# A second buffer of masked keys in a banded attention stage, and another order in four mixture stages

### What does this kernel compute?

```python
# every mixture: x = x + 0.5 * ffn(layernorm(x)), top 2 of 8 experts and one shared expert
logits = xf @ router                      # layer 1: relu(xf @ Wr1 + br1) @ Wr2 + br2
gates = softmax(logits); tg, ti = top_k(gates, 2)
out = shared(xf) + sum over the two experts of weight * expert(xf)

# the band (layer 1), 8 heads of 16
sim = einsum('bhid,bhjd->bhij', qn, kn)   # normalised queries and keys
dist = sqrt(clip(2.0 * (1.0 - sim), 0.0, 4.0))
attn = softmax(where(|i - j| <= 32, -0.5 * dist, -1e9) / 0.5)
attn = attn * gate;  attn = attn / (attn.sum(-1) + 1e-10)
out = einsum('bhij,bhjd->bhid', attn, V)
curv = sigmoid(relu(out @ W1.T + b1) @ W2.T + b2)    # its mean gives the penalty
result = penalty factor * out @ Wo.T + bo
```

### Which lines change?

In the band's last stage `kT` and `qT` get two buffers each, and keys are written two trips ahead; one semaphore counted three times a trip becomes three, one for each writing engine; the orders of ScalarE and VectorE within a trip change. In the mixtures the powers are taken in four parts (blocks 0, 1, 2 to 3, 4 to 7) instead of three, VectorE makes statistics and normalises in another order, and in the first kind (gated) TensorE's transposes of block j + 3 come last in a trip.

```diff
 # gated mixture, GpSimd (the other kind: the same parts, the last ahead of the scatters)
-            dispatch.pool_rstd(pool, 1, 4, 1)
+            dispatch.pool_rstd(pool, 1, 2, 1)
+            dispatch.pool_rstd(pool, 2, 4, 2)
             dispatch.pool_bias(pool)
...
-                if j == 0:
-                    dispatch.pool_rstd(pool, 4, 8, 2)
+                if j == 1:
+                    dispatch.pool_rstd(pool, 4, 8, 3)
 # gated mixture, TensorE
                     dispatch.pe_logits(pe, j + 2)
-                if j + 3 < TRIPS:
-                    dispatch.pe_transpose(pe, j + 3)
                 if j:
                     below(j - 1)
                 if j + 1 < TRIPS:
                     dispatch.pe_positions(pe, j + 1)
+                if j + 3 < TRIPS:
+                    dispatch.pe_transpose(pe, j + 3)
 # gated mixture, ScalarE
             dispatch.act_second_rows(act, 0)
+            parts(1)
             dispatch.act_exp(act, 0)
-            parts(1)
 # gated mixture, VectorE
             dispatch.dve_normalise(dve, 0, 1)
+            dispatch.dve_normalise(dve, 1, 2)
             dispatch.dve_stats(dve, 2)
             dispatch.dve_stats(dve, 3)
-            dispatch.dve_normalise(dve, 1, 2)
             dispatch.dve_shift(dve, 0)
+            dispatch.dve_stats(dve, 4)
             dispatch.dve_top2(dve, 0)
...
-            for j in range(4, TRIPS):
+            for j in range(5, TRIPS):
                 dispatch.dve_stats(dve, j)
...
+                if j == 1:
+                    dispatch.dve_normalise(dve, 4, 4)
...
-                if j == 0:
-                    dispatch.dve_normalise(dve, 4, 3)
 # the other mixture, TensorE
-                above(j, 1)
                 if j + 2 < TRIPS:
                     dispatch.pe_logits(pe, j + 2)
+                above(j, 1)
 # the other mixture, VectorE
             dispatch.dve_normalise(dve, 0, 1)
-            dispatch.dve_stats(dve, 2)
-            dispatch.dve_stats(dve, 3)
             dispatch.dve_normalise(dve, 1, 2)
+            for j in range(2, TRIPS - 1):
+                dispatch.dve_stats(dve, j)
             dispatch.dve_shift(dve, 0)
-            dispatch.dve_normalise(dve, 2, 2)
+            dispatch.dve_stats(dve, TRIPS - 1)
             dispatch.dve_top2(dve, 0)
...
-            dispatch.dve_normalise(dve, 3, 2)
             dispatch.dve_shift(dve, 1)
-            dispatch.dve_stats(dve, 4)
+            dispatch.dve_normalise(dve, 2, 3)
...
+            dispatch.dve_normalise(dve, 3, 3)
             x_low(1)
             dispatch.dve_slots(dve, 1)
-            for j in range(5, TRIPS):
-                dispatch.dve_stats(dve, j)
             dispatch.dve_bias(dve)
 # band's last stage
-        qT = sb("qT", [P, BLOCK])
-        kT = sb("kT", [P, B_HEADS, KEYS, P])
+        qT = [sb(f"qT{i}", [P, BLOCK]) for i in range(2)]
+        kT = [sb(f"kT{i}", [P, B_HEADS, KEYS, P]) for i in range(2)]
...
-                    pe.wait_ge(s.keys_ready, at(j, 3, 3))
+                    pe.wait_ge(s.keys_of_act, j + 1)
+                    pe.wait_ge(s.keys_of_dve, j + 1)
+                    pe.wait_ge(s.keys_of_pool, j + 1)
 # ScalarE, one trip
-                if not last_of(j):
-                    keys(j + 1)
                 for t in range(GROUP):
                     exps(j, t)
-                for t in range(GROUP):
-                    keep_exps(j, t)
-                    if not first_of(j):
-                        if t == 1:
-                            tail_1(j - 1)
-                        if t == 2:
-                            tail_2(j - 1)
-                    if not last_of(j) and t >= 2:
-                        roots(j + 1, t - 2)
+                keep_exps(j, 0)
+                if not first_of(j):
+                    tail_1(j - 1)
+                if two_left(j):
+                    key(j + 2, p, OF_ACT[0])
+                keep_exps(j, 1)
+                if two_left(j):
+                    key(j + 2, p, OF_ACT[1])
+                    queries(j + 2, p)
+                if not first_of(j):
+                    tail_2(j - 1)
+                keep_exps(j, 2)
+                if not last_of(j):
+                    roots(j + 1, 0)
+                    roots(j + 1, 1)
+                keep_exps(j, 3)
                 if not last_of(j):
                     roots(j + 1, 2)
                     roots(j + 1, 3)
                 if not first_of(j):
                     tail_3(j - 1)
 # GpSimd, the keys
-                wait(pool, s.sim_full, at(j, GROUP, 0))
+                wait(pool, s.sim_full, at(j, GROUP, -GROUP))
...
-                if not last_of(j):
-                    keys(j + 1)
+                if two_left(j):
+                    keys(j + 2, p)
 # VectorE, one trip
-                if not last_of(j):
-                    keys(j + 1)
+                weights(j, 0)
+                if not first_of(j):
+                    output(j - 1)
+                weights(j, 1)
                 for t in range(GROUP):
-                    weights(j, t)
-                    if t == 0 and not first_of(j):
-                        output(j - 1)
                     if not last_of(j):
                         squared(j + 1, t)
+                    if t + 2 < GROUP:
+                        weights(j, t + 2)
+                    if t == 0 and two_left(j):
+                        keys(j + 2, p)
+                    if t == 1 and not last_of(j):
+                        copy_v(j + 1, 1 - p)
                     if t == 2 and not first_of(j):
                         curvature(j - 1)
                 factors(j)
-                if not last_of(j):
-                    copy_v(j + 1, 1 - p)
```

More of the change, by code:

```diff
@@ L979, in _ @@
                     dispatch.dve_tables(dve)
+                if j == 1:
+                    dispatch.dve_normalise(dve, 4, 4)
                 if j and j + 4 < TRIPS:
-                    dispatch.dve_normalise(dve, j + 4, 3)
+                    dispatch.dve_normalise(dve, j + 4, 4)
                 if j:
@@ L1343, in _ @@
                     x_low(j + 1)
-                if j and j + 4 < TRIPS:
-                    dispatch.dve_normalise(dve, j + 4, 3)
+                if j + 4 < TRIPS:
+                    dispatch.dve_normalise(dve, j + 4, 4)
                 if j and j + 1 < TRIPS:
@@ L2499, in band_windows @@
         o_ps, tail_ps = (ctx.enter_context(nc.psum_tensor(f"bw_{n}", [P, 512], F32)) for n in ("o", "tail"))
-        s = stage_sems(nc, ctx, "bw", "passed keys_ready v_ready sim_full clipped roots exps masked expT_full expT_ready summed esum_step recip_ready factor_ready "
+        s = stage_sems(nc, ctx, "bw", "passed keys_of_act keys_of_dve keys_of_pool v_ready sim_full clipped roots exps masked expT_full expT_ready summed esum_step recip_ready factor_ready "
                                      "o_full out_ready outT_full outT_ready h_full h_ready curv_full curv_ready z_full z_ready biased")
@@ L2504, in band_windows, with in_window_trips, scores @@
         last_of = lambda j: isinstance(j, int) and j == TRIPS - 1
+        two_left = lambda j: not isinstance(j, int) or j < TRIPS - 2
+        def in_window_trips(eng, one_trip):
+            one_trip(0, 0)
+            with eng.Fori(0, TRIPS // 2 - 2) as i:
+                one_trip(2 * i + 1, 1)
+                one_trip(2 * i + 2, 0)
+            for j in range(TRIPS - 3, TRIPS):
+                one_trip(j, j % 2)
         @block.tensor
         def _(pe):
-            def scores(j, t):
+            def scores(j, p, t):
                 if t == 0:
-                    pe.wait_ge(s.keys_ready, at(j, 3, 3))
+                    pe.wait_ge(s.keys_of_act, j + 1)
+                    pe.wait_ge(s.keys_of_dve, j + 1)
+                    pe.wait_ge(s.keys_of_pool, j + 1)
                 wait_alone(pe, s.clipped, at(j, GROUP, t - 1), s.passed)
@@ L2515, in scores @@
                         last = nc.tensor.matmul(sim_ps[t % 2][seg, g, 0:4 * WIDE].rearrange("p (h k m) -> p h k m", h=4, k=WINDOW),
-                                                qT[:, t * P + SEG * b:t * P + SEG * (b + 1)], kT[:, 4 * g:4 * g + 4, t:t + WINDOW, seg],
+                                                qT[p][:, t * P + SEG * b:t * P + SEG * (b + 1)], kT[p][:, 4 * g:4 * g + 4, t:t + WINDOW, seg],
                                                 start=True, stop=True, skip_group_check=True)
@@ L2566, in trip @@
                     if not last_of(j):
-                        scores(j + 1, t)
+                        scores(j + 1, 1 - p, t)
                     if not first_of(j):
@@ L2579, in _ @@
             for t in range(GROUP):
-                scores(0, t)
-            in_trips(pe, trip)
+                scores(0, 0, t)
+            in_window_trips(pe, trip)
             turn(TRIPS - 1)
@@ L2588, in _, with key, queries, keys @@
         def _(act):
-            def keys(j):
-                wait(act, s.sim_full, at(j, GROUP, 0))
+            def key(j, p, h):
```

(46 more changed lines are left out.)

### Where does the old version spend its time?

One profiled execution on the slowest core, in us unless ns is written; L12 is line 12 of the kernel. 1 busy time (PEld: TensorE's weight loads), 2 busy tenths in 40 slices (PEclk: granted clock), 3 DMA queues, 4 the chain that ended last, 5 costly groups with the idle time before them and its releaser, 6 DMA issues. The chain is left out here.

```text
span 2832.2 us, 85356 instructions
## 1 busy us (share of the span) xinstructions
PE 2060.4 (73%) x34174; PEld 1672.8 (59%) x34174; DVE 1949.3 (69%) x4625; ACT 1397.4 (49%) x2280; POOL 1134.8 (40%) x929
## 2 busy tenths in 40 slices
PE   3678489999999996567568994765666555557895
PEld 2567378888888885456446993552222233336795
DVE  4678678887777776667664444598999777764443
ACT  1545344444444442435445551368999644435452
POOL 3655455444444443545555561002000222216464
PEclk7789699999999997679868995685555678868998
DMA  4123200000000000122331222003333000021224
GB/s 110 44 85 99 82 3 0 0 0 0 0 0 0 0 0 3 33 74 75 99 97 57 81 67 70 0 0 60 59 59 58 2 2 0 0 74 39 77 77 118
DMA packets 103650, 120.78 MB, mean 43 GB/s; under 512 B 23224, under 2 KB 85288, under 8 KB 102848
## 3 DMA queue, kind: packets, MB, share of 16 engines
q1 hardware_dynamic: 82544, 80.39, 11.7%
q0 software_dynamic: 18176, 37.79, 4.0%
q10 hardware_dynamic: 2768, 0.55, 0.2%
HBM read 60.00 MB, written 46.20 MB: 37 GB/s over the span
## 5 line engine op out<-in xcount | busy, mean ns | idle before, releaser
L2451 DVE CUSTOM_DVE_ANT_0 be_logs<-be_joint,be_logs 128x1024 f32<-128x1024 f32 x256 | 293.3, 1224 | 10.2 <-ACT be_logs L2434 9.2
L2434 ACT ACTIVATE be_logs<-be_joint,b_tiny 128x1024 f32<-128x1024 f32 x256 | 283.9, 1115 | 19.5 <-PE be_joint L2419 11.9
L2419 PE MATMUL be_joint<-be_parts_k,be_parts_q 64*128 64x512 f32 x512 | 202.4, 789 | 108.8 <-DVE be_sums L2451 91.3
L2657 POOL TENSOR_TENSOR bw_kT<-b_knT,b_head_of 128x768 f32<-128x768 f32 x40 | 58.5, 1497 | 440.2 <-POOLq L63 287.3
L446 POOL DMA_INDIRECT d_pairs<-s_y_tile,s_x_tiles x156 | 179.1, 1148 | 130.8 <-DVE s_y_tile L1388 105.1
L446 POOL DMA_INDIRECT d_pairs<-g_y_tile,g_x_tiles x156 | 160.6, 1029 | 141.5 <-ACT g_y_tile L883 100.9
L2419 PEld LDWEIGHTS be_joint<-be_parts_k,be_parts_q 64*128 64x128 f32 x512 | 73.7, 285 | 237.3 <-DVE be_sums L2451 216.5
L1736 POOL TENSOR_TENSOR m_roped_q<-m_raw_q,kg_xn 128x512 f32<-128x512 f32 x64 | 82.7, 1292 | 310.7 <-ACT m_raw_q L1667 310.7
L1218 PE MATMUL s_ps_y<-s_down,s_a_tile 128*128 x1248 | 151.7, 275 | 0.0
L1388 DVE TENSOR_SCALAR s_y_tile<-s_ps_y,s_x_tiles 128x128 f32<-128x128 f32 x156 | 47.5, 346 | 150.5 <-PE s_ps_y L1218 86.0
L1498 PE MATMUL m_front<-m_xnT,kg_xn 128*128 128x128 f32 x1024 | 146.7, 287 | 1.0 <-ACT m_xnT L1655 0.6
(11 more groups left out here) (498 smaller groups left out, 6370.0 us busy)
## 6 DMA issues: line engine op xcount, KB each, us to landing
g_x_tiles<-d_rows SPq DMA_DIRECT2D x78, 132.0 KB
s_x_tiles<-d_rows SPq DMA_DIRECT2D x78, 132.0 KB
d_rows<-d_rows SPq DMA_DIRECT2D x32, 132.0 KB
s_down<-L_ffn_We SPq DMA_DIRECT2D x16, 256.0 KB, 5.0
be_parts_q<-be_high_q SPq DMA_DIRECT2D x64, 64.0 KB, 2.3
be_parts_q<-b_soft_q SPq DMA_DIRECT2D x64, 64.0 KB, 2.3
be_parts_k<-be_high_k SPq DMA_DIRECT2D x60, 64.0 KB, 2.3
be_parts_k<-b_soft_k SPq DMA_DIRECT2D x60, 64.0 KB, 2.3
```

Source lines behind the costliest of these rows:

```text
L2419: last = nc.tensor.matmul(joint_ps[k % DEPTH][:, a, :], parts[b % 2][0][rows, i * P:(i + 1) * P], parts[b % 2][1][rows, half * 512:(half + ...
L2434: nc.scalar.activation(logs[k % DEPTH][:, :, :], joint_ps[k % DEPTH][:, :, :], ACT.Ln, bias=A.tiny[:, :]).then_inc(s.log_ready, 1)
L2451: nc.vector.tensor_tensor_reduce(out=flat, in0=joint_ps[k % DEPTH][:, :, :].rearrange("p a j -> p (a j)"), in1=flat, scale=1.0, scalar=0.0 ...
```

### How long did it take before?

| what | value |
|---|---|
| median of the timed runs | 2843.09 us |
| the profiled execution: its time, and its span | 2834.01 us, 2832.2 us |
| TensorE, busy in the span | 2060.4 us, 73% |
| VectorE, busy | 1949.3 us, 69% |
| ScalarE, busy | 1397.4 us, 49% |
| GpSimd, busy | 1134.8 us, 40% |
| mean granted clock of TensorE | 0.799 of full speed |
| first and last scores of the band's last stage | start at 2235.6 and 2474.9 us |

### What did the forecast say?

The prediction took VectorE to become the bound in the band's last stage, where no engine was full before. From 2843 us it took 45, 3 and 4 us to reach 2791 us, 8 times in 10 between 2772 and 2816.

### Did it help?

The edit saved 2.7% of the run time.

The kernel takes 2764.94 us (2761.03 to 2767.18) against 2842.62 us before: the ratio is 0.9727, with a 95% interval from 0.971 to 0.9744, so 77.7 us or 2.7% less. The profiled executions differ by 70.9 us of span (2832.2 and 2761.3 us). The kernel before scatters by several us from execution to execution (2830 to 2848 us in all its runs here), so the two numbers don't disagree.

A forecast was written before the change was run, and what follows sets the result against it.

The forecast's parts named there:

- VectorE becomes the bound, at 22.2 us of work plus 1 to 2 us of gaps, about 23.5 us a trip: Band's last stage: with the new order VectorE's unchanged work sets the trip, about 23.5 us instead of 30.
- A trip of 30 us before, 6.5 us saved in each, 45 us: Band's last stage: each of seven trips falls from 30 to about 23.5 us, 45 us saved in all.
- 3 us from the first trip's keys: Start of the band's last stage: the first trip's keys no longer wait for all its scores, perhaps 3 us saved.
- 1 us in each of four mixtures, 4 us: Mixtures: the wait for the power goes and the bias is ready sooner; net 1 us saved in each of four stages.
- VectorE's 3.0 us for a power: Mixtures: VectorE's wait for the power of blocks 1 to 3, 3.0 us in a stage, was to go.
- a loss against the gain: Router-with-hidden-layer mixtures: block 2 is normalised later and TensorE passes its hidden layer before the first block's products; not sized separately.
- The way to slower: Value copies delay the band's last two clippings, trips stay at 30 us, mixtures lose too: 2859 us; chance of slower 0.04.
- The feared 4 us more in each mixture: Part of the slower case: late normalising costs each of the four mixtures about 4 us.

### Why the forecast had the direction and the cause, and too small a size

The forecast was 2791 us, between 2772 and 2816; the kernel takes 2764.9 us, 77.7 us less than before where 52 were forecast. Of the missing 26 us, some 10 belong to the two gated mixtures, 7 to 8 to the band's last stage, and the other 8 were not placed by any run.

**The main cause.** In the band's last stage TensorE and VectorE waited for each other: weights of a tile, turning them, scores of the next trip's tile, clipping, and only then the next weights. The change breaks this ring by another order within a trip: VectorE makes weights two tiles ahead of the clippings and puts the copies of the values in the gap, and ScalarE's order is changed to suit. The band's change alone took the kernel from 2837.8 to 2782.1 us. With the new order and a single buffer of keys it took 2786.3 us; with two buffers of keys and the old order 2837.9 us, as before. So the order is the cause. The second buffer of masked keys measured some 4 us on top, which is not clear of noise. VectorE's waits for scores in the stage fell from 62.8 to 16.9 us, and a full trip from 34.15 to 26.62 us. How much of this is ScalarE's order was not tried.

**VectorE becomes the bound, at 22.2 us of work plus 1 to 2 us of gaps, about 23.5 us a trip.** The kind of bound was right: in a full trip VectorE is busy 24.0 of 26.6 us. The size was not. A full trip holds 24 us of VectorE's work and not 22.2, as these 22.2 us were read in a window of 30 us and a trip was 34.15 us long; and the gaps are 2.6 us. That the mean interval between two scalings of the output is 23.74 us, close to the 23.5 forecast, is luck: it counts the short intervals at the stage's end, of 23.3, 23.5 and 12.9 us, and in the first of these VectorE is busy only 19.5 us. That the copies had to fill the gap was shown by putting them back behind the factors: a full trip of 31.9 us, and 2809.9 us for the kernel.

**A trip of 30 us before, 6.5 us saved in each, 45 us.** This term was too small by 6 us. The 30 us were the width of the window in which the busy times were read, and no period of the loop. The seven intervals between the scalings of the output, which VectorE does once a trip, add up to 217.5 us before and 166.2 us after: 51.3 us saved, 7.33 us in the mean and 7.53 us in a full trip. So the trip before and the trip after were both taken some 3 to 4 us too short, and the two errors mostly cancelled in the difference.

**3 us from the first trip's keys.** The first output did come 3.4 us sooner after the first keys (54.8 instead of 58.2 us), but not for the reason given. With early keys and the old order it came 7.7 us later: GpSimd wrote ten heads' keys in a row, and nine of VectorE's copies beside them took 14.5 us instead of 8.6. In the full change the new order made up for that loss: with the new order and a single buffer the first output came 51.1 us after the first keys.

**1 us in each of four mixtures, 4 us.** This is the step that failed most. The gated mixtures' change alone took 12.3 us off (ratio 0.9951, between 0.9931 and 0.9970), against 2 us forecast for the two. The forecast priced one wait, VectorE's 3.0 us for a power. It did not follow the first block through: normalising block 1 moved from 9.4 to 4.3 us after the second gated stage's start, and the bias and the first products behind it from 34.9 and 36.3 us to 30.5 and 31.9 us. The rest of that stage's 9 us came in the seven trips behind. In both phases together the kernel with this change alone took 237.9 us, and the kernels with the old gated order 247 to 254 us. The three lines, before and after, with their starts:

```profile
1131.54 1.62 DVE L215 TENSOR_SCALAR g_xn<-X,g_ln_mv,g_ln_rstd 128x128 f32<-128x128 f32 x4 [2.76 <-POOL g_ln_rstd L208]
...
1157.03 1.35 DVE L395 TENSOR_TENSOR g_down_bias<-g_x_tiles,g_down_bias 1x1152 fp32r<-1x1152 f32 x1
1158.41 1.41 DVE L923 SCALAR_TENSOR_TENSOR g_shared<-g_ps_h,w_b,g_shared 128x512 f32<-128x512 f32 x2
```

```profile
1123.11 1.11 DVE L215 TENSOR_SCALAR g_xn<-X,g_ln_mv,g_ln_rstd 128x128 f32<-128x128 f32 x4 [0.23 <-POOL g_ln_rstd L208]
...
1149.31 1.35 DVE L395 TENSOR_TENSOR g_down_bias<-g_x_tiles,g_down_bias 1x1152 fp32r<-1x1152 f32 x1
1150.69 1.41 DVE L924 SCALAR_TENSOR_TENSOR g_shared<-g_ps_h,w_b,g_shared 128x512 f32<-128x512 f32 x2
```

Moving TensorE's transposes to the end of a gated trip, alone, gave 2839.2 against 2841.6 us, which can't be told from nothing. For the mixtures of layer 1 the forecast named a loss against the gain, as TensorE must pass its hidden layer before the first block's products and block 2 is normalised later; in the traces their first phases changed by -2.6 and +0.1 us. The waits for the bias and the power went, and TensorE's wait for the router's hidden layer grew from 5.4 to 10.1 us. It comes back in the five trips behind the first, at up to 3.2 us, where before the trips had it once, at 4.6 us. That fits TensorE's new order, which asks for the logits before the products that used to fill this time. The logits of block 2 itself did not wait, so that its late normalising is not the cause. TensorE's order was not tried alone.

**What stays open.** The band's change alone (55.7 us) and the gated mixtures' change alone (12.3 us) add to 68.0 of the 77.7 us. What layer 1's mixtures give was not timed by itself, and the sum of the ratios' distances from 1 (2.03% and 0.49%, against 2.73%) leaves 0.2%, which is about the width of the intervals. Nor is it settled how the gated gain divides between the powers in four parts and the orders of VectorE and ScalarE.

**The way to slower.** The value copies were feared to hold up the last two clippings so that roots and exponentials come late. The two clippings do come behind the copies, at 2311.3 and 2312.3 us in a trip near the middle of the stage after the change. But the factors behind them last until 2319.1 us, while ScalarE has the last two roots, a copy, the table load and the first exponential done at about 2316.7 us. The feared 4 us more in each mixture did not come either: no first phase grew by more than 0.1 us.

### What carries over to other kernels?

Where two engines wait for each other in a ring and neither is full, put the work of the next step, and any work that waits for nothing, into the gap of the fuller engine. Here the order was worth 51 us, and the buffer that came with it some 4 us, which is not clear of noise. Take a loop's period from the starts of an instruction that runs once a trip, and not from a window's width; look at the intervals one by one, since the mean over all of them (31.07 us here) can hide the length of a full trip (34.15 us). And price an earlier start by how far the first block's whole chain moves, not by the one wait that goes.

### What did the runs show of the hardware?

Some of VectorE's instructions wait for about a whole instruction of GpSimd when both work from on-chip memory. VectorE's multiplication of 128x32 elements took 1.40 us beside GpSimd's key writes of 1.47 us each, and 0.19 us in the last trip, when GpSimd was idle. The masking of weights took 2.06 us beside GpSimd's addition of 1.26 us, and 0.95 us without. Nine copies of 32x512 took 14.52 us beside ten key writes, 8.64 us beside five, and 3.87 us with GpSimd idle. GpSimd pays too: the ten key writes took 16.05 us beside the copies, where five took 7.17 us in a later trip. VectorE's busy time in a trip is 24.0 us with GpSimd's keys beside it and 19.5 us in the fifth interval between scalings of the output, where GpSimd writes no keys. Two steps of the factors after the change, from VectorE's timeline, beside GpSimd's key writes and then in the last trip, with GpSimd idle:

```profile
2314.95 1.40 DVE L2723 TENSOR_TENSOR bw_eden<-bw_grec,bw_esum 128x32 f32<-128x32 f32 x1
2316.39 1.38 DVE L2725 TENSOR_SCALAR bw_eden<-bw_eden 128x32 f32<-128x32 f32 x1
...
2430.32 0.19 DVE L2723 TENSOR_TENSOR bw_eden<-bw_grec,bw_esum 128x32 f32<-128x32 f32 x1
2430.55 0.18 DVE L2725 TENSOR_SCALAR bw_eden<-bw_eden 128x32 f32<-128x32 f32 x1
```

The Trainium skill's page "SBUF — State Buffer", section "Who interferes with whom", states that the two engines share a pair of ports as an exclusive lock for a whole instruction, and that a VectorE instruction with two inputs in on-chip memory, or in a two-port mode, needs it. By that rule the trace agrees: the small multiplication lasts about one key write, while the reciprocals, with one input (0.35 us), and the clippings, with one input from the matmul banks (0.96 us), kept their time beside GpSimd.
